# A quarter of the pair interactions computed with the batch on the partitions and summed by VectorE

**Profile.** One profiled execution on the slowest core, in us unless ns is written; L12 is line 12 of the kernel. 1 busy time (PEld: TensorE's weight loads), 2 busy tenths in 40 slices (PEclk: granted clock), 3 DMA queues, 4 the chain that ended last, 5 costly groups with the idle time before them and its releaser, 6 DMA issues.

```text
span 909.1 us, 10942 instructions
## 1 busy us (share of the span) xinstructions
PE 861.9 (95%) x4648; PEld 314.1 (35%) x4648; DVE 592.9 (65%) x516; ACT 68.8 (8%) x118; POOL 484.0 (53%) x518
## 2 busy tenths in 40 slices
PE   0869999999999999999999999999999999999998
PEld 0324333333333333333333333333333333333333
DVE  0135787888765468788766548888875558888860
ACT  0110000000110010000010010000010110000001
POOL 6777777777777777453377775433377730000000
PEclk9997999999999999999999999999999999999999
DMA  9411111111111111000011110000011100000000
GB/s 323 175 27 28 27 27 27 27 27 28 27 27 27 28 28 27 16 20 12 13 27 27 27 27 21 18 13 13 13 26 27 28 15 1 1 1 1 1 1 1
DMA packets 22704, 27.94 MB, mean 31 GB/s; under 512 B 11280, under 2 KB 11808, under 8 KB 22656
## 3 DMA queue, kind: packets, MB, share of 16 engines
q0 software_dynamic: 16384, 16.81, 8.2%
q1 hardware_dynamic: 4368, 8.65, 2.7%
q10 hardware_dynamic: 1904, 1.78, 0.6%
HBM read 27.20 MB, written 0.01 MB: 30 GB/s over the span
## 4 chain that ended last, share of the span: by engine, by line
PE 91%; POOL 5%; issue 2%; ACT 1%; DMA 1%; DVE 0%
PE t_ps L361 51%; PE acc_ps L372 26%; POOL gathered L203 5%; PE side_ps L382 5%; PE side_ps L333 4%; PE side_ps L389 2%; PE t_ps L382 2%; ACT emb_t L245 1%; PE t_ps L389 1%; DMA ids_sb<-ids 0%; PE side_ps L347 0%; DMA gathered<-tbl,ids_sb 0%; PE side_ps L398 0%; DVE prod L305 0%; ACT h_sb L266 0%
## 5 line engine op out<-in xcount | busy, mean ns | idle before, releaser
L305 DVE TENSOR_TENSOR prod<-t_ps,emb_t 128x1024 f32<-128x1024 f32 x512 | 592.6, 1218 | 287.6 <-PE t_ps L361 287.6
L203 POOL DMA_INDIRECT gathered<-tbl,ids_sb x512 | 483.3, 944 | 252.8 <-issue 152.4
L361 PE MATMUL t_ps<-emb_t,k_sb 64*128 64x512 f32 x2048 | 482.4, 608 | 0.0
L361 PEld LDWEIGHTS t_ps<-emb_t,k_sb 64*128 64x128 f32 x2048 | 186.7, 187 | 262.5 <-issue 151.7
L372 PE MATMUL acc_ps<-prod,selector 128*32 128x512 f32 x2048 | 246.3, 598 | 1.3 <-DVE prod L305 1.3
L372 PEld LDWEIGHTS acc_ps<-prod,selector 128*32 128x32 f32 x2048 | 53.4, 109 | 175.8 <-issue 89.5
L245 ACT COPY emb_t<-side_ps 128x512 f32<-128x512 f32 x64 | 37.4, 585 | 514.5 <-PE side_ps L333 512.5
L333 PE MATMUL side_ps<-ident,gathered 128*128 128x128 f32 x256 | 43.7, 295 | 30.5 <-DMA gathered<-tbl,ids_sb 25.8
L333 PEld LDWEIGHTS side_ps<-ident,gathered 128*128 128x128 f32 x256 | 28.0, 145 | 80.1 <-issue 72.4
L382 PE MATMUL side_ps<-pij,w_fold 128*128 128x512 f32 x96 | 44.4, 606 | 4.0 <-ACT emb_t L245 4.0
L382 PEld LDWEIGHTS side_ps<-pij,w_fold 128*128 128x128 f32 x96 | 17.3, 190 | 27.7 <-issue 22.2
(11 more groups left out here) (21 smaller groups left out, 22.4 us busy)
## 6 DMA issues: line engine op xcount, KB each, us to landing
k_sb<-kern SPq DMA_DIRECT2D x16, 512.0 KB, 15.3
gathered<-tbl,ids_sb POOLq DMA_INDIRECT x512, 2.4
pij<-dense_t ACTq DMA_DIRECT2D x64, 2.0 KB
h_sb<-w_ext ACTq DMA_DIRECT2D x2, 256.0 KB, 4.0
h_sb<-w ACTq DMA_DIRECT2D x2, 256.0 KB, 5.1
w_sb<-w ACTq DMA_DIRECT2D x1, 512.0 KB, 15.8
ids_sb<-ids SPq DMA_DIRECT2D x1, 256.0 KB, 4.2
y<-y_sb ACTq DMA_DIRECT2D x4, 2.0 KB
```

What stands on the lines that cost most here:

```text
L203: nc.gpsimd.indirect_dma_start(out=gathered[:, c % NE, bt, jj * EMB:(jj + 1) * EMB], out_offset=None, in_=tables[f], in_offset=bass.Indire ...
L305: nc.vector.tensor_tensor(prod[:, at % NP], t_ps[:, at % NTB], p, ALU.mult).then_inc(prod_ready, 1)
L361: done = nc.tensor.matmul(t_ps[:, at % NTB, n, :], k_sb[rows, u, :], emb_t[rows, c, :], start=True, stop=True)
```

**Timings so far.**

| what | before |
|---|---|
| median of 3 runs | 910.96 us (910.89 to 911.35) |
| profiled execution, its own time / span | 910.87 us / 909.1 us |
| TensorE matmul busy | 861.9 us (95%), 4648 instructions |
| VectorE busy | 592.9 us (65%), 516 instructions |
| GpSimd busy | 484.0 us (53%) |
| ScalarE busy | 68.8 us (8%) |
| chain that ended last | TensorE 91%, GpSimd 5%, issue 2% |

**Reference program.**

```python
e = stack([tbl_f[ids[:, f]] for f in range(32)], axis=1)       # 2048 x 32 x 64, float32
rows, cols = triu_indices(32, k=1)                             # 496 pairs
pij = einsum('bpe,dpe,bpd->bp', e[:, rows], kernel, e[:, cols])
z = pij @ W.T + b                                              # 2048 x 256
h = concatenate([z, dense_ctx], axis=1)                        # 2048 x 272
h = maximum(h @ W_top1 + b_top1, 0)                            # 512 wide
h = maximum(h @ W_top2 + b_top2, 0)                            # 256 wide
y = h @ W_top3                                                 # 2048 x 1
```

**Patch.** Of the 128 units of a part, 32 are taken in groups of four consecutive units (`QUADS`), which share the newer block and have four neighbouring older blocks. For each group and each 128 samples, the samples' columns of `emb_t` are the stationary operand and the four units' pair matrices the moving one, so that the samples come out on the partitions. VectorE multiplies by the gathered rows as they came from the tables, and reduces over the 64 values of each pair along the free axis. The 128 sums of a part are turned by TensorE and copied by ScalarE into the fourth slice of `pij`. The gathered rows of blocks 0 to 11 are kept through the part. The quads are interleaved with the units of their block; `prod` has seven buffers in place of eight, `h2_sb` lies in `pij`, and the positions of the transposes and layers are counted in the new order.

```diff
+QUAD = 4
+QUADS = [(6, 0), (8, 0), (9, 4), (10, 0), (11, 4), (12, 8), (13, 4), (14, 8)]
+QUAD_UNIT = [UNITS.index(((c, 0, m), (c, 1, m))) for c, m in QUADS]
+QUAD_PAIRS = 4 * QUAD
+T_UNITS = [u for u in range(NU) if not any(first <= u < first + QUAD for first in QUAD_UNIT)]
+NTU = len(T_UNITS)
...
-NE, NP, NTB = 8, 8, 3
+NTB = 3
+NPT, NPB = 7, 5
+KEPT = 12
+NE = KEPT + 2
+VECTOR_SUMS = (True,)
...
+def place(c):
+    return c if c < KEPT else KEPT + c % 2
...
+def products(width):
+    order = []
+    for c in range(BLOCKS):
+        units = [(True, n) for n, u in enumerate(T_UNITS) if UNITS[u][0][0] == c]
+        quads = [(False, q, bt) for q, (block, _) in enumerate(QUADS) if block == c for bt in range(width // P)]
+        both = [((n + 0.5) / len(units), x) for n, x in enumerate(units)]
+        both += [((n + 0.4) / len(quads), x) for n, x in enumerate(quads)]
+        diagonal = [x for x in units if c % 2 == 0 and x == units[-1]]
+        order += [x for _, x in sorted(both) if x not in diagonal] + diagonal
+    return order
...
-                    if jj == 0:
-                        wait(pool, transposed, BLOCKS * part + c - NE + 1)
+                    if jj == 0 and c < KEPT and part:
+                        pool.wait_ge(prod_ready, BASE[part - 1] + FINAL_AS_ROWS[part - 1][c] + 1)
+                    if jj == 0 and c >= KEPT:
+                        wait(pool, transposed, BLOCKS * part + c - 1 if c >= KEPT + 2 else BLOCKS * (part - 1) + c + 3)
...
+            def copy_turn(part, group):
+                act.wait_ge(turned, B_KT * part + group + 1)
+                width = WIDTHS[part]
+                nc.scalar.copy(pij[:, T_KT + group, 0:width], side_ps[:, 0:width]).then_inc(turn_ready, 1)
...
+            def multiply_quad(part, i, q, bt):
+                at, number, first = BASE[part] + i, QUAD_NUMBER[part, i], QUADS[q][1]
+                dve.wait_ge(t_ready, at + 1)
+                if number >= NPB:
+                    vector = by_vector(number - NPB)
+                    dve.wait_ge(vector_summed if vector else scalar_summed, sums_before(number - NPB + 1, vector))
+                p = gathered[:, bt, first:first + QUAD, :].rearrange("p (o m) n -> p o (m n)", o=1)
+                nc.vector.tensor_tensor(quad_prod[:, number % NPB], t_ps[:, at % NTB], p.broadcast_to([P, 2, PB]), ALU.mult
+                                        ).then_inc(prod_ready, 1)
+
+            def sum_quad(number):
+                part, i, q, bt = QUAD_OPS[number]
+                dve.wait_ge(prod_ready, BASE[part] + i + 1)
+                wait(dve, turned, B_KT * (part - 1) + q // QUADS_PER_KT + 1)
+                nc.vector.tensor_reduce(out=quad_sums[:, bt, q * QUAD_PAIRS:(q + 1) * QUAD_PAIRS],
+                                        in_=quad_prod[:, number % NPB].rearrange("p h (s e) -> p (h s) e", e=EMB),
+                                        axis=AXIS.X, op=ALU.add).then_inc(vector_summed, 1)
+
             for part in range(PARTS):
-                for u in range(NU):
...
+                for i, x in enumerate(OPS[part]):
+                    if x[0]:
+                        multiply_unit(part, i, x[1])
+                    else:
+                        multiply_quad(part, i, x[1], x[2])
+                    before = (part, i - 1) if i else (part - 1, len(OPS[part - 1]) - 1)
+                    if before in QUAD_NUMBER and by_vector(QUAD_NUMBER[before]):
+                        sum_quad(QUAD_NUMBER[before])
...
+            def turn_sums(part, group):
+                until = quad_ops_until(part, group)
+                pe.wait_ge(scalar_summed, sums_before(until, False))
+                pe.wait_ge(vector_summed, sums_before(until, True))
+                for bt in range(WIDTHS[part] // P):
+                    done = nc.tensor.transpose(side_ps[:, bt * P:(bt + 1) * P], quad_sums[:, bt, group * P:(group + 1) * P], ident[:])
+                done.then_inc(turned, 1)
...
+            def interact_quad(part, i, q, bt):
+                at, u, c = BASE[part] + i, QUAD_UNIT[q], QUADS[q][0]
+                wait_for_operands(part, i, u + QUAD - 1)
+                for half in range(2):
+                    rows = slice(EMB * half, EMB * half + EMB)
+                    done = nc.tensor.matmul(t_ps[:, at % NTB, half, :], emb_t[rows, c, bt * P:(bt + 1) * P],
+                                            k_sb[rows, u:u + QUAD, :].rearrange("p u n -> p (u n)"), start=True, stop=True)
+                done.then_inc(t_ready, 1)
...
```

More of the change, by code:

```diff
@@ L10 @@
 ACT = mybir.ActivationFunctionType
+AXIS = mybir.AxisListType
 BATCH, FIELDS, EMB, DENSE = 2048, 32, 64, 16
@@ L17 @@
 PB = 512
-PARTS = BATCH // PB
+WIDTHS = (512, 512, 512, 512)
+PARTS = len(WIDTHS)
+STARTS = [sum(WIDTHS[:part]) for part in range(PARTS)]
 BT = PB // P
@@ L64, with tile_row, quad_row @@
+def tile_row(t, parity):
+    return t // KT_TILES, 32 * (t % COLS) + 2 * (t // COLS % SLOTS) + parity
+def quad_row(q, half, m, parity):
+    at = q * QUAD_PAIRS + half * 2 * QUAD + 2 * (m - QUADS[q][1]) + parity
+    return T_KT + at // P, at % P
+def place(c):
+    return c if c < KEPT else KEPT + c % 2
 DENSE_ROWS = []
-for _u in range(NU):
+for _n, _u in enumerate(T_UNITS):
     if UNITS[_u][0][0] == UNITS[_u][0][2]:
-        DENSE_ROWS += [pij_row(2 * _u, 1), pij_row(2 * _u + 1, 0)]
-TRANSPOSE, FOLD, LAYER1, LAYER2, LAYER3, PRODUCT, SUMS = range(7)
@@ L71 @@
-SUMS_AT = [SUM_UNITS * (s + 1) + SUM_LAG - 1 for s in range(NS)]
+        DENSE_ROWS += [tile_row(2 * _n, 1), tile_row(2 * _n + 1, 0)]
+def products(width):
[8 more added lines that the diff above has]
+    return order
@@ new lines, in newest, with in_emb_t @@
+def newest(x):
+    return max(c for c, _, _ in UNITS[T_UNITS[x[1]]]) if x[0] else QUADS[x[1]][0]
+def in_emb_t(x):
+    return {b for c, _, m in UNITS[T_UNITS[x[1]]] for b in (c, m)} if x[0] else {QUADS[x[1]][0]}
+OPS = [products(width) for width in WIDTHS]
+BASE = [sum(len(ops) for ops in OPS[:part]) for part in range(PARTS + 1)]
+FIRST_USE = [[min(i for i, x in enumerate(ops) if newest(x) >= c) for c in range(BLOCKS)] for ops in OPS]
+FINAL_USE = [[max(i for i, x in enumerate(ops) if c in in_emb_t(x)) for c in range(BLOCKS)] for ops in OPS]
@@ new lines, with by_vector @@
+FINAL_AS_ROWS = [[max([-1] + [i for i, x in enumerate(ops) if not x[0] and c in range(QUADS[x[1]][1], QUADS[x[1]][1] + QUAD)])
+                  for c in range(BLOCKS)] for ops in OPS]
+UNIT_AT = [{x[1]: i for i, x in enumerate(ops) if x[0]} for ops in OPS]
+QUAD_OPS = [(part, i, x[1], x[2]) for part, ops in enumerate(OPS) for i, x in enumerate(ops) if not x[0]]
+QUAD_NUMBER = {(part, i): n for n, (part, i, _, _) in enumerate(QUAD_OPS)}
+def by_vector(n):
+    return VECTOR_SUMS[n % len(VECTOR_SUMS)]
@@ L74, in after_sums, with sums_before, quad_ops_until @@
+def sums_before(n, vector):
+    return sum(by_vector(x) == vector for x in range(n))
+def quad_ops_until(part, group):
+    return max(n for n, (at, _, q, _) in enumerate(QUAD_OPS) if at == part and q // QUADS_PER_KT == group) + 1
+TRANSPOSE, FOLD, TURN, LAYER1, LAYER2, LAYER3, PRODUCT, SUMS = range(8)
+SUMS_AT = sorted(BASE[part] + UNIT_AT[part][SUM_UNITS * (s + 1) - 1] + SUM_LAG for part in range(PARTS) for s in range(NS))
 def after_sums(at):
-    return at - (at - SUM_LAG) % SUM_UNITS
-TRANSPOSE_FIRST = [-1, 0, 2, 4] + [FIRST_USE[c] - min(2 * c - 6, 8) for c in range(4, BLOCKS)]
@@ L80 @@
-TRANSPOSE_OTHER = [after_sums(3 * c - 9 if c < 4 else FIRST_USE[c] - 8) for c in range(BLOCKS)]
+    return max([x + 1 for x in SUMS_AT if x + 1 <= at], default=at)
 FOLD_AT = (-1, 0, 2, 4, 8)
-LAYER1_AT = [NU + after_sums(u) for u in (8, 14, 20, 26)]
-LAYER2_AT = [NU + after_sums(u) for u in (32, 38)]
-LAYER3_AT = NU + after_sums(44)
 def tensor_order():
@@ L89, in tensor_order @@
     for part in range(PARTS):
[L90 to L98, removed]
+        base, end = BASE[part], BASE[part + 1]
+        for c in range(BLOCKS):
+            if part == 0:
+                at = (-1, 0, 2, 4)[c] if c < 4 else FIRST_USE[part][c] - min(2 * c - 6, 8)
+            else:
+                at = after_sums(base + (3 * c - 9 if c < 4 else FIRST_USE[part][c] - 8))
+            steps.append((at, TRANSPOSE, TRANSPOSE, part, c))
+        for group in range(B_KT):
+            until = max(i for i, x in enumerate(OPS[part]) if not x[0] and x[1] // QUADS_PER_KT == group)
+            steps.append((after_sums(base + until + 8), TURN, TURN, part, group))
+        steps += [(after_sums(end + at), LAYER1, LAYER1, part, m) for m, at in enumerate((10, 16, 22, 28))]
+        steps += [(after_sums(end + at), LAYER2, LAYER2, part, m) for m, at in enumerate((34, 40))]
+        steps.append((after_sums(end + 46), LAYER3, LAYER3, part, 0))
+        steps += [(base + i, PRODUCT, PRODUCT, part, i) for i in range(len(OPS[part]))]
+        steps += [(base + UNIT_AT[part][SUM_UNITS * (s + 1) - 1] + SUM_LAG, SUMS, SUMS, part, s) for s in range(NS)]
```

(93 more changed lines are left out.)

76 lines of the change are left out of this document (42 added, 34 removed).

**After the run.** The edit cost 5.3% of the run time.

| | before | after |
|---|---|---|
| median | 910.96 us | 959.89 us (958.18 to 960.69, 4 runs) |
| ratio to before | 1 | 1.0534 (95% interval 1.0515 to 1.0552) |
| profiled execution, its own time / span | 910.87 / 909.1 us | 959.36 / 957.5 us |

The kernel became 49 us slower. It lies outside the forecast range (899 to 943 us), on the side that was forecast.

A forecast was written before the change was run, and what follows sets the result against it. TensorE set the pace before; VectorE was to become the limit in blocks 10 to 14 (+24 us) and the first part's 6 to 9 (+5), with -12 elsewhere: +17, less some 3 hidden, giving 925 us, range 899 to 943.

The forecast's parts named there:

- The direction: Whole kernel: slower, with a chance of 0.72, against 0.22 for faster and 0.06 for within 0.2%.
- The price of a reduce: 128 added reduces on VectorE: 1.16 us each, as for a multiply over the same 1024 elements a partition, 148 us.
- The strongest way to the other side: Reduce runs in about half a multiply's time, TensorE stays the limit everywhere, about 870 us; faster was given 0.22.
- Blocks 10 to 14 become VectorE's: Each part's blocks 10 to 14: VectorE needs 95 us against 89 before, +6 us a part, +24 us over four.
- Blocks 6 to 9 of the first part: VectorE needs 51 us there for 32 operations, 12 of them quads, against about 46 us before: +5 us.
- Blocks 6 to 9 of the other three parts: TensorE, also with the previous part's layers, stays the limit; 4 of 6 us of saved sums survive, -12 us.

**Why the prediction was too low.**

(A block is the rows of two fields; the quads lie in blocks 6 and 8 to 14 of each of the four parts. A layer chunk is one of the seven pieces in which the dense layers of the part before run on TensorE; those of layers 1 and 2 take 3.7 us.)

The direction was right, and the main cause is the one forecast: 128 reduces of 1.21 us each on VectorE, placed where VectorE has no time for them. With the reduces cut to a sixteenth of their values, and nothing else changed, the kernel took 895.1 us in place of 959.9 us, 16 us less than before the change. So the reduces cost 65 us, against 16 us that all the rest of the change brings (with what was left of them, 0.21 us each).

- *The price of a reduce*, estimated at a multiply's 1.16 us, was right: both start every 1.13 us, and the trace has 1210 ns for a reduce of 1024 values a partition against 1217 ns for a multiply. The strongest way to the other side, a reduce at half that price, did not come about.
- The Trainium skill, VectorE: DVE Perf Modes, section "The perf-mode tier table (the rule you actually need)", lists `tensor_reduce` at the base rate in every case and `tensor_tensor` in float32 too. The trace agrees, with 1210 and 1217 ns.
- *Blocks 10 to 14 become VectorE's*, 95 us a part against 89: right. They took 94.1 to 94.7 us against 89.6 to 90.6 (one product more than was reckoned, in both kernels), +18.8 us in sum where +24 was forecast.
- *Blocks 6 to 9 of the first part*, +5 us: right, 46.5 to 52.4 us.
- *Blocks 6 to 9 of the other three parts*, -12 us, because TensorE "stays the limit there" and 4 of the 6 us of sums that it saves in each would survive: this is the step that failed. They took 8.4, 8.1 and 7.2 us longer, +24 us, and the 36 us between are as much as the whole miss (959.9 us against 925; the other errors cancel). TensorE's sum of work was taken as the time of the stretch, because it is the larger of the two. But the limit changes from TensorE to VectorE and back within it: the layer chunks of 3.7 us stand behind the sums, and the quads between them are VectorE's. VectorE's own work in the second part's stretch rose by 13.2 us, from 36.94 to 50.18 us, while its waits for TensorE fell by only 4.9 us, from 25.2 to 20.3 us; together they are the 70.5 us.

Separate runs say what the 36 us are made of. With the reduces cut to a sixteenth these blocks took 12.4 us less in the three parts together; without a hold of TensorE that the forecast did not have (told below) 10.2 us less. The 13 us that are left are the 12 us of saving that was forecast and did not come, and 1 us. The two edits were not run together, so this sum is an estimate.

How far the two engines can be evened out, three runs show. With layers 2 and 3 moved to later blocks these blocks fell from 70.5 to 58.2 us and the later ones rose by 6.7 us, the kernel to 944.5 us. The move takes away the hold too, 3.9 us of this fall; of the other 8.4 us 6.7 came back, so a layer chunk costs time even where TensorE has 10 us idle in the stretch. With the chunks given out by single matmuls over four operations, VectorE waited as long as before, 20.9 us in 13 waits, and the kernel took 969.9 us: cutting finer within the same four operations bought nothing with the three `t_ps` buffers that stand between the two engines. With nine of the reduces of a part moved into VectorE's waits the kernel took 950.6 us: part of the waits can be used.

- *Not seen at all*: in the new order eight transfer issues of ScalarE stand ahead of the copy that frees the bank TensorE needs next. TensorE stood for 3.2 us, once in each of three parts, and then ran at a lower clock for about 3 us. With these transfers issued by SyncE the kernel took 949.3 us, so this hold is 10.6 us of the 49, 10.2 us of them in the blocks of the failed step. It was found only in the trace of the kernel after.

What stays open: without that hold and with the reduces nearly gone, blocks 6 to 9 would by the two separate runs still take about 62 us, as long as before the change, although TensorE has the sums of 12 units less to do there, 12 x 0.48 = 5.8 us. TensorE's groups in these blocks of the second part show where that went, first before the change, then with the reduces cut to a sixteenth:

```profile
L361 PE MATMUL t_ps<-emb_t,k_sb 64*128 64x512 f32 x128 | 29.6, 602 | 0.0
L372 PE MATMUL acc_ps<-prod,selector 128*32 128x512 f32 x136 | 16.4, 598 | 0.0
```

```profile
L519 PE MATMUL t_ps<-emb_t,k_sb 64*128 64x512 f32 x84 | 22.6, 643 | 0.3 <-DVE quad_prod L425 0.2
L528 PE MATMUL t_ps<-k_sb,emb_t 64*128 64x512 f32 x48 | 12.9, 613 | 0.0
L548 PE MATMUL acc_ps<-prod,selector 128*32 128x512 f32 x92 | 11.1, 598 | 0.0
```

The sums fell by 5.3 us, but the interaction matmuls rose by 5.9 us, from 29.6 to 22.6 + 12.9 = 35.5 us, for nearly the same number of records (128 and 132). About 1 us of that is the low clock after the hold. For the rest, an operation without sums may run at the price of VectorE's product alone, 1.13 us against 0.93 us of TensorE's matmuls. That was not tried by itself, nor were the two edits run together.

**What to carry to other kernels.**

Reckon a stretch between two engines by the larger of their sums only if the work is mixed alike within what the buffers between them hold (here three); where each in turn is the limit for longer than that, one engine's work and its waits for the other add. Before work is moved to an engine that is idle a third of the time, look at where that idle time lies and what ends it: here 287.6 us of idle time stood against 155 us of new work, and taking 128 us of that away again still made the kernel 65 us faster. After any change of order, look at what now stands ahead of a small copy on a shared queue.

**What the runs showed of the hardware.**

A reduce of 1024 float32 values a partition to 16 took 1210 ns, of 64 values (4 of every 64) 208 ns. From these two, an estimate: (1210 - 208) / 960 = 1.04 ns for each value and some 0.14 us beside it. Instructions in a row started every 1.13 us, so the records overlap by about 0.08 us.

When eight transfer issues on ScalarE had held TensorE up for 3.2 us, it ran at near half its clock for a few microseconds. Busy time by stretch of the kernel after, where the third figure from the end is the granted clock:

```profile
346.50:350.00 3.50, 0.31 (x6) 0.08 (x4) 2.32 (x3) 0.95 (x2) 0.00 (x0) 0.93 0.02 5
350.00:353.30 3.30, 3.30 (x22) 1.65 (x24) 0.19 (x1) 0.27 (x1) 0.00 (x0) 0.56 0.00 1
353.30:360.00 6.70, 5.68 (x28) 1.69 (x25) 6.70 (x7) 0.00 (x0) 0.00 (x0) 1.00 0.00 0
```

TensorE had been busy for 0.31 of 3.50 us; then the granted clock was 0.56 on the mean of 3.3 us, that is near 1.2 GHz, and 1.00 (2.4 GHz) behind it. Eight records of interaction matmuls took 2.93 us there, and 1.99 us where SyncE issued the transfers, the hold was gone and the clock stayed at 1.00. The Trainium skill, TensorE: Matmul & The Clock Gate, "Part 1: The HAM clock gate", tells of these two levels and of a fall to the lower one when the engine has been idle; the trace agrees.
